# From a dense layer to attention: the norm between them on ScalarE, its transposes between two gate halves, and the values' transposes ahead of the scores

**Profile.** How to read it: one execution, slowest core, us unless ns; L and a number is a source line. 1 busy time by engine, 2 the same in 40 slices (tenths; PEclk the granted TensorE clock), 3 DMA queues, 4 the chain that set the end, 5 groups by cost and what they waited for, 6 DMA issues and landing times. The chain is left out here.

```text
span 3004.8 us, 38116 instructions
## 1 busy us (share of the span) xinstructions
PE 2953.7 (98%) x13984; PEld 2454.5 (82%) x13984; DVE 1812.8 (60%) x2581; ACT 1225.4 (41%) x2623; POOL 1140.3 (38%) x781
## 2 busy tenths in 40 slices
PE   7999999999999999999999999999999999999998
PEld 6787888888878888888888888788888888888887
DVE  6788533333589999999999999842222222222224
ACT  5555221221256666666666666731211121211212
POOL 5787332222234444444444444622322222232222
PEclk9999999999999999999999999999999999999999
DMA  3000110000132222222222222210010000010001
GB/s 131 1 22 22 45 43 22 21 22 7 45 94 63 71 60 70 61 66 65 60 74 74 70 61 68 84 63 22 22 42 22 21 22 22 21 39 25 1 1 56
DMA packets 61899, 135.39 MB, mean 45 GB/s; under 512 B 9233, under 2 KB 9617, under 8 KB 60561
## 3 DMA queue, kind: packets, MB, share of 16 engines
q1 hardware_dynamic: 61712, 132.95, 14.6%
HBM read 90.71 MB, written 8.65 MB: 33 GB/s over the span
## 5 line engine op out<-in xcount | busy, mean ns | idle before, releaser
L686 POOL TENSOR_TENSOR ffn_in_lo<-ffn_inner,ffn_in_hi 128x512 fp32r<-128x512 f32 x192 | 249.6, 1300 | 1079.2 <-ACT ffn_in_hi L682 1079.2
L682 ACT ACTIVATE ffn_in_hi<-ffn_inner 128x512 fp32r<-128x512 f32 x192 | 121.4, 632 | 533.9 <-DVE ffn_inner L698 355.4
L44 PE MATMUL S<-xT_hi,ffn_w_hi 128*128 128x512 f32 x768 | 299.2, 390 | 0.0
L46 PE MATMUL S<-xT_hi,ffn_w_lo 128*128 128x512 f32 x768 | 298.9, 389 | 0.0
L45 PE MATMUL S<-xT_lo,ffn_w_hi 128*128 128x512 f32 x768 | 298.8, 389 | 0.0
L698 DVE TENSOR_TENSOR ffn_inner<-B,ffn_gated 128x512 f32<-128x512 f32 x64 | 44.2, 691 | 296.4 <-PE B L46 275.9
L698 DVE TENSOR_TENSOR ffn_inner<-S,ffn_gated 128x512 f32<-128x512 f32 x64 | 44.2, 691 | 290.7 <-PE S L46 284.2
L1819 POOL TENSOR_TENSOR lag_rnorm<-lag_norm,minus_half 128x8 f32<-128x8 f32 x64 | 105.4, 1647 | 298.4 <-DVE lag_norm L2076 298.4
L44 PE MATMUL B<-xT_hi,lag_w_hi 128*128 128x512 f32 x512 | 206.3, 403 | 0.5 <-DVE lag_c L1870 0.5
L44 PE MATMUL A<-xT_hi,lag_w_hi 128*128 128x512 f32 x512 | 206.0, 402 | 0.0
L46 PE MATMUL A<-xT_hi,lag_w_lo 128*128 128x512 f32 x512 | 200.6, 392 | 0.0
(11 more groups left out here) (425 smaller groups left out, 8064.0 us busy)
## 6 DMA issues: line engine op xcount, KB each, us to landing
lag_raw<-in_head_weights SPq DMA_DIRECT2D x64, 256.0 KB, 4.5
lag_b_row<-lag_b_scratch SPq DMA_DIRECT2D x64, 256.0 KB, 3.3
lag_rot_q<-lag_r SPq DMA_DIRECT2D x128, 128.0 KB, 2.3
lag_rot_k<-lag_r SPq DMA_DIRECT2D x128, 128.0 KB, 2.4
ffn_raw<-in_expert_gate SPq DMA_DIRECT2D x16, 512.0 KB, 3.6
ffn_raw<-in_expert_up SPq DMA_DIRECT2D x16, 512.0 KB, 4.5
ffn_raw<-in_expert_down SPq DMA_DIRECT2D x16, 512.0 KB, 5.4
ffn_raw<-in_dense_gate SPq DMA_DIRECT2D x8, 512.0 KB, 3.6
```

Source lines behind the costliest of these rows:

```text
L44: pe.matmul(out, lh, rh, start=first and k == 0, stop=False)
L46: done = pe.matmul(out, ll, rh, start=False, stop=last and k == n - 1)
L682: act.activation(self.in_hi[t % 2][:, f, :], self.inner[f], ACT.Copy).then_inc(self.s_hhi, 1)
L686: pool.tensor_tensor(self.in_lo[t % 2][:, f, :], self.inner[f], f32(self.in_hi[t % 2][:, f, :]), ALU.subtract).then_inc(self.s_hlo, 1)
```

**Starting point.**

- median of three runs: 3005.43 us (3004.82 to 3006.68)
- the profiled execution: 3006.57 us, span 3004.8 us
- TensorE busy over the span: 2953.7 us (98%)
- VectorE, ScalarE, GpSimd busy: 60%, 41%, 38%
- TensorE busy, 900 to 1700 us (attention slots): 100%
- VectorE busy, 1100 to 1300 us (attention slots): 193.45 of 200 us
- TensorE busy, 775 to 900 us (the joint and the first slots): 117.87 of 125 us
- granted TensorE clock, 775 to 790 us, and 790 to 900 us: 0.89, and 1.00 of full speed

**Reference program.**

```python
# dense feed-forward part of the first layer, then its norm ("norm1")
h = silu(x @ Wg.T) * (x @ Wu.T)
x = layernorm(x + h @ Wd.T)
# attention of the second layer
q, k, v = (causal_dwconv(silu(x @ W)) for W in (Wq, Wk, Wv))
q, k = rotate(q), rotate(k)
q, k = q / norm(q), k / norm(k)
for s in range(4):
    out += (sum(q * lag(k, s)) * scale * sigmoid(lag(x @ Wa, s) * (x @ Wb))) * lag(v, s)
out = out * rsqrt(mean(out ** 2)) * norm_w * silu(x @ Wz)
x = layernorm(x + out @ Wout)
```

**Change tried.**

- `norm1` becomes the variant whose last pass runs on ScalarE (scale and bias in an activation); VectorE keeps the statistics, GpSimd the root and the product for the bias.
- In the last unit of the dense layer VectorE takes the statistics of a batch behind its sums; ScalarE's list is rewritten for the last two batches, with the normalisation between its splits. The last batch's statistics move ahead of the attention's first slot, its last pass into it, on ScalarE.
- TensorE makes the first batch's transposes between the two gate halves of the last batch, after the second batch's sums are done.
- In each slot of the attention the values' transposes move from the slot's end to the next slot, ahead of the scores; ScalarE's scaling of the values moves behind its second tap.
- The transposes of the last factor row move behind those of the squares.

```diff
-        norm1 = Norm(nc, ctx, "norm1", mem)
+        norm1 = ScalarNorm(nc, ctx, "norm1", mem, 2)
...
+                def turn_values(st):
+                    pe.wait_ge(s_cv, st.s * TAPS + TAPS)
+                    until(pe, s_osq, st.s)
+                    turn_tiles(T, cv, s_vt)
+
...
                 for u in range(1, UNITS):
                     for t in range(BATCH):
                         if u == UNITS - 1 and t == 2:
-                            turn1.turn(pe, 0, D, norm1.s_row,
-                                       free=lambda tt: pe.wait_ge(dense.s_acc, ((UNITS - 1) * BATCH + 1) * TPB + tt + 1))
-                        if t + 1 < BATCH:
+                            dense.gate_up(pe, u, t + 1, (0,))
+                            pe.wait_ge(dense.s_acc, (u * BATCH + 2) * TPB)
+                            turn1.turn(pe, 0, D, norm1.s_row)
+                            dense.gate_up(pe, u, t + 1, (1,))
+                        elif t + 1 < BATCH:
                             dense.gate_up(pe, u, t + 1)
...
                     if l1:
+                        turn_values(l1)
                         score(l1)
...
-                    if f.s == 1:
-                        factors.turn_row(pe, 3)
                     if l1:
                         mix(l1)
...
                     turn_tiles(S1, squares[0], s_nrm)
+                    if f.s == 1:
+                        factors.turn_row(pe, 3)
                     if l2:
                         out_projection(l2, (2, 3))
-                    pe.wait_ge(s_cv, f.s * TAPS + TAPS)
-                    until(pe, s_osq, f.s)
-                    turn_tiles(T, cv, s_vt)
...
+                step(dense, UNITS - 1, 2)
+                norm1.normalise(act, 0)
+                dense.silu(act, UNITS - 1, 3, 0)
+                dense.inner_hi(act, UNITS - 1, 3, 0)
+                turn1.high(act, 0)
+                norm1.normalise(act, 1)
+                dense.silu(act, UNITS - 1, 3, 1)
+                dense.inner_hi(act, UNITS - 1, 3, 1)
+                turn1.high(act, 1)
+                norm1.normalise(act, 2)
...
-                    if l1:
-                        normed_values(l1)
                     if f.s == END:
                         scale_rows(0, (0, 1))
                     act.wait_ge(s_a2, f.s + 1)
...
                     act.activation(c2, B, ACT.Copy, scale=weight(f, 1, TAPS)).then_inc(s_tap, 1)
+                    if l1:
+                        normed_values(l1)
...
                     if f.s == 0:
+                        norm1.normalise(act, 3)
...
-                        if u == UNITS - 1 and t > 1:
-                            turn1.low(dve, t - 2)
-                            dense.added(dve, u, t - 1)
-                            normed(norm1, t - 1)
-                        if t + 1 < BATCH:
+                        if u == UNITS - 1 and t == 2:
+                            dense.chunk(dve, u, 3, 0)
+                            turn1.low(dve, 0)
+                            dense.chunk(dve, u, 3, 1)
+                        elif u == UNITS - 1 and t == 3:
+                            turn1.low(dve, 1)
+                        elif t + 1 < BATCH:
                             chunks_of(dense, u, t + 1)
...
-                        if u == UNITS - 1 and t == 1:
-                            dense.added(dve, u, 0)
-                            normed(norm1, 0)
                         dense.add(dve, u, t)
+                        if u == UNITS - 1:
+                            dense.added(dve, u, t)
+                            norm1.statistics(dve, t)
```

More of the change, by code:

```diff
@@ L932, in layers @@
         route = Route(nc, ctx, expert_weight, a["temperature"], a["numbers"])
-        small("spacing", 136 - TPB * (6 + 2) - 4 * NTT)
+        small("spacing", 120 - TPB * (6 + 2) - 4 * NTT)
         with ExitStack() as room:
@@ L1341, in _ @@
                 out_projection(before_last, (0, 1))
+                turn_values(last_step)
                 score(last_step)
@@ L1555, in _ @@
                 for u in range(1, UNITS):
-                    for t in range(BATCH):
+                    for t in range(BATCH if u + 1 < UNITS else 2):
                         step(dense, u, t)
@@ L1564, in _ @@
                                 factors.split_hi(act)
-                        elif u == UNITS - 1 and t > 1:
-                            turn1.high(act, t - 2)
+                step(dense, UNITS - 1, 2)
[8 more added lines that the diff above has]
+                norm1.normalise(act, 2)
                 act.wait_ge(s_tables, 48)
@@ L1784, in _ @@
                     for t in range(BATCH):
+                        if u == UNITS - 1 and t == 3:
+                            norm1.root(pool, 0)
+                            norm1.root(pool, 1)
                         step(dense, u, t)
@@ L1791, in _ @@
                                 factors.split_lo(pool)
-                        if u == UNITS - 1 and t == 2:
-                            norm1.root(pool, 0)
-                            norm1.root(pool, 1)
                 norm1.root(pool, 2)
+                norm1.root(pool, 3)
                 pool.wait_ge(s_rotation, 32)
@@ L1811, in _ @@
                     pool.tensor_tensor(r2, c2, cos, ALU.mult).then_inc(s_cos, 1)
-                    if f.s == 0:
-                        norm1.root(pool, 3)
                     pool.wait_ge(s_sqr, f.s * 2 + 2)
@@ L1861, in chunks_of @@
                         layer.chunk(dve, u, t, f)
-                def normed(norm, g):
-                    norm.statistics(dve, g)
-                    norm.normalise(dve, g)
                 def tap(n, st, src, out, shift, done):
@@ L2049, in _ @@
                         factors.take(dve, 0, 0)
-                        dense.added(dve, UNITS - 1, BATCH - 1)
-                        normed(norm1, 3)
                     elif f.s == 1:
```

**Effect.** The edit hardly moved the run time (-0.36%).

The kernel after takes 2995.19 us (median of five runs, 2994.31 to 2996.86), the kernel before, run beside it, 3006.68 us (3004.82 to 3008.41). The ratio is 0.9964 with a 95% interval of 0.9954 to 0.9975, so the kernel after is 11.5 us faster (7.5 to 13.8). The profiled execution took 2994.31 us.

A forecast was written before the change was run, and what follows sets the result against it. TensorE was taken to set the pace, with VectorE close behind. From 3005.4 us, 7 us for the slots and 4 us for the joint were subtracted, giving 2994 us, range 2987 to 3002.

The forecast's parts named there:

- 7 us from the slots: Attention slots, first term: moving the values' four transposes ahead of the scores saves 0.11 us in each of 63 slots.
- 4 us from the joint: Joint of dense layer and attention, second term: TensorE's 2.8 and 2.0 us waits go, some returns; 4 us gain.
- Moving the norm's last pass to ScalarE is worth nothing in itself: Around the change: TensorE sets the pace, so taking the norm's last pass off VectorE alone gains nothing.
- The half gate covers a 2.0 us wait: Joint: the half gate ahead of the first transposes covers TensorE's 2.0 us idle time for a dense-layer sum.
- The first slot's 2.8 us wait moves into the next slot and dissolves: Attention's first slot: TensorE's 2.8 us idle time for the values' taps moves into the next slot.
- 0.11 us in each slot: Each slot: the values' four transposes cost 0.55 us alone, about 0.44 us ahead of the scores; 0.11 us saved.
- 20.2 us of VectorE's idle time over 57 slots: Slots: VectorE idles 0.35 us each ahead of the values' taps, more than the 0.11 us a slot should lose.
- the 0.4 us by which the scores came later: Rival, slots: later scores delay VectorE 0.4 us in each of 63; some 14 us loss, 3019 us; over 0.2% slower: 0.04.

**Why the total was right and its two terms were not.**

The forecast was 2994 us, 11 us less: 7 us from the slots and 4 us from the joint. The total came out (2995.19 us), but the split was the other way round: 7 to 8 us from the joint and about 3 us from the slots. That it fits is luck: the joint gave 3 to 4 us more than forecast and the slots 3 to 4 us less. The main cause of the gain is the joint between the dense layer and the attention, where TensorE no longer stops for sums and taps that stood behind the norm in VectorE's list: with everything changed but the values' transposes, which stayed at the slots' end (the norm's part, below), the kernel was 7.2 us faster (2998.62 against 3005.82 us) with slots no shorter than before.

**"Moving the norm's last pass to ScalarE is worth nothing in itself": wrong for the pass together with its new order.** VectorE is not full at the joint (busy 100.3 of 125 us between 775 and 900 us), but its list is in order. In the kernel before it normalised the first batch ahead of the sums that TensorE's transposes wait for. VectorE's timeline there (start us, us, engine, line, what, count, [idle before <- for whom]):

```profile
776.20 2.46 DVE L459 BATCH_NORM_STATS2 norm_stats<-x_tok 128x6 f32<-128x512 f32 x4
...
780.27 1.92 DVE L476 TENSOR_SCALAR x_tok<-x_tok,norm_mv,norm_rstd 128x512 f32<-128x512 f32 x4 [1.12 <-POOL norm_rstd L470]
782.10 0.68 DVE L710 TENSOR_TENSOR x_tok<-T,x_tok 128x512 f32<-128x512 f32 x1
```

The product in T, the first of four, had ended at 776.8 us in TensorE's timeline, but its sum starts at 782.10 us, behind statistics, root and normalisation. In the kernel after, the sums come first, and each waits for its own product alone. With the first transposes put back ahead of the gate product and all else as after, TensorE stopped for 0.8 us instead of 2.05. So VectorE's new list took off the larger part of the stop, and the half gate product ahead of the transposes the rest, worth 1.0 us by the trace. The last pass went to ScalarE and the statistics went behind the sums in the same kernels, so what either earns without the other stays open.

**The half gate covers a 2.0 us wait: right in direction, but the wait was under-priced.** Behind the 2.05 us stop the granted clock of TensorE stood at 0.50 between 785 and 787 us, its lower level of 1.2 GHz, and the matmuls between 786.03 and 787.74 us started 0.43 us apart instead of 0.23. From the last matmul ahead of the stop (780.49 us) to the first of the next gate product (785.46 us) and on to its seventh (788.07 us) 7.58 us pass; after the change, for the same transposes and six matmuls without a stop, the ordinary starts make 0.23 + 1.67 + 0.09 + 6 x 0.23 = 3.4 us. So the stop cost about 4.2 us: 2.2 us until the first transpose, 0.3 us while the transposes followed VectorE's sums one by one, and 1.7 us as clock, which is also what granted clocks of 0.88, 0.50 and 0.77 in the three stretches of 2 us from 783 us on come to. The clock's part was in reach beforehand: the granted clock of 0.89 between 775 and 790 us was in the profile before. The Trainium skill ("TensorE: Matmul & The Clock Gate", section "What's actually happening") says that the lower rate is the default and that activity releases it. By that, the traces agree in part: behind the stop of 2.05 us the granted clock was 0.50 and came back to 1.00 by 790 us while TensorE worked, but behind one of 2.79 us, 50 us later, it stayed at 1.00.

**The first slot's 2.8 us wait moves into the next slot and dissolves: half right.** With the values' transposes at the slots' end and all else changed the wait shrank to 1.2 us: VectorE no longer took statistics and normalised (2.46 and 2.89 us in the trace before) ahead of the taps, and stood idle 4.9 us for ScalarE's part of them instead. With the values' transposes moved and the norm as before, a wait of 2.3 us on the factor rows' copy behind the same taps took its place. Two smaller waits, which the forecast did not list, went as well. One of 1.3 us for ScalarE's squares shrank to 0.5 us with the norm's part and went with the values' transposes. One of 1.0 us ahead of the last factor row's transposes is gone in all kernels that have the norm's part and make these behind the squares' transposes; which of the two removed it was not run. The stop and its clock, some 4.2 us, and the first two slots' waits, 5.1 us before and 1.2 us after, make about 8 us, against 7.9 us in the joint of the two traces and a forecast of 4.

**0.11 us in each slot: the piece came true, the slot did not.** The mean start-to-start times of the pieces of a slot on TensorE, 41 slots between 1000 and 1700 us (differences of start times in the timelines):

| piece | before | after |
|---|---|---|
| output projection ahead of the values' transposes, or of A | 1.546 | 1.470 |
| values' transposes | 0.383 | 0.435 |
| projection A, the first | 2.819 | 2.745 |
| scores | 0.813 | 0.818 |
| the other output projection | 1.458 | 1.474 |
| projection A, the second | 2.751 | 2.743 |
| mixing | 0.832 | 0.856 |
| gate Z | 2.858 | 2.868 |
| the rest (B, two transposes) | 3.512 | 3.517 |
| slot | 16.97 | 16.93 |

The first three rows are the isolated transposes with their two changes of kind, from the three-part products to plain fp32 work and back: 4.748 against 4.650 us, 0.10 us saved against a forecast of 0.11. The other rows give back 0.05 us. Half of that is the mixing, and there it is VectorE's lag: TensorE's next product, gate Z, needs the third tap into bank B (`lag_c`). The timeline of PE and VectorE in such a slot of the kernel after:

```profile
1314.15 1.06 PE L1200 MATMUL O<-lag_prob,lag_values 128*128 128x131 f32 x8
1314.26 0.74 DVE L1880 SCALAR_TENSOR_TENSOR lag_c<-B,lag_conv,lag_c 128x509 f32<-128x509 f32 x1
...
1315.06 0.50 PE L44 MATMUL B<-xT_hi,lag_w_hi 128*128 128x512 f32 x1
```

The tap ends at 1315.00 us and Z starts at 1315.06, 0.91 us behind the mixing's start, where it is 0.82 us in slots where the tap is early. In 25 of the 41 slots the mixing took over 0.83 us with Z 0.05 us behind that tap, in the kernel before in 13 of 41. The forecast had set 20.2 us of VectorE's idle time over 57 slots, 0.35 us each, against the later scores; but that time came in 43 waits, so not every slot had it. So VectorE did come in, but with 0.02 us a slot and not with the 0.4 us by which the scores came later, and its waits for the scores came to 0.6 us in 57 slots. The other 0.03 us, slightly wider starts in Z and the output projection, have no wait in the profile, and their cause is left open.

Two runs measure the slots' term: with only the first step's values moved, or none, and the norm's part in place a slot is 16.984 us; with all moved it is 16.924 to 16.927 us, with or without the norm's part. That is 0.06 us a slot, some 3.6 us in 63 slots, of which the tail behind the last slot gives about 1 us back: from the last slot's squares to the end there are 1096.4 us with the transposes at the slots' end (three traces) and 1097.4 to 1098.2 us with them ahead of the scores (three traces). Within the last range the granted clock of the tail differs from one trace to the next: between 1905 and 1925 us it was 0.91 after the whole change and 1.00 with the first batch's transposes put back. The norm's part alone earned 7.2 us and the values' transposes alone 4.3 us, which adds up to the whole of 11.5 us.

**How the transposes save.** In the kernel before, the weight loads stood idle for 0.31 us ahead of the lone transposes in every slot. One such slot:

```profile
1314.21 0.39 PE L44 MATMUL OP<-lag_w_hi,lag_y_hi 128*128 128x512 f32 x1
1314.22 0.19 PEld L45 LDWEIGHTS OP<-lag_w_lo,lag_y_hi 128*128 128x128 f32 x1
...
1314.61 0.22 ACT L1455 ACTIVATION_READ_ACCUMULATOR T<-T,lag_rnorm 128x1 f32 x1
...
1314.94 0.42 PEld L1206 LDWEIGHTS T<-ident,lag_cv 128*128 128x128 f32 x4 [0.31 <-issue]
```

The profile names no releaser, but the transposes started 0.14 us behind the end of ScalarE's last sum of squares in each of 41 slots, while VectorE's last tap had ended 0.55 to 1.8 us ahead of them. Ahead of the scores that sum has ended 5.5 us before. The Trainium skill ("TensorE: Matmul & The Clock Gate", section "Step-by-step: what each phase is for") says that the next weights are loaded while a matmul is under way. By that, the trace agrees: the load at 1314.22 us ran under the matmul that had started at 1314.21 us. Ahead of the lone transposes the weight loads idled 17.7 us in 57 slots before, and not at all after. On TensorE's matmuls this wait was worth 0.08 us a slot (1.546 against 1.470 us) and the spared change of kind 0.07 us (2.819 against 2.745 us), less 0.05 us by which the four transposes take longer ahead of the scores than they did ahead of A (0.435 against 0.383 us).

**What to carry to other kernels.**

Price a stop of the pacing engine with what follows it: look at the granted clock in the few microseconds behind the stop, not only at the idle time, and look in each trace, as the length of the stop did not tell it here. An engine that has idle time can still hold up the chain, if its list puts slow work ahead of what others wait for; ask what stands in front of each awaited instruction. A gain of a tenth of a microsecond in each slot is only kept where the next engine has that much to spare in every slot, not on average.

**What was not expected of the hardware.**

A stop of TensorE of 2.05 us was followed by half clock and cost 1.7 us more by it, in the kernel before and again with the values' transposes moved alone; one of 0.8 us, with the same transposes behind it, left the clock at 1.00. But a stop of 2.79 us, 50 us later in the kernel before, left it at 1.00 too, and one of 2.3 us at that place, with the values' transposes moved alone, was followed by half clock and cost 3.4 us by it. What decides is left open. And a matmul that follows a change from plain fp32 transposes back to the three-part products starts the next one 0.32 us later (1315.36 and 1315.68 us in the kernel before) instead of 0.23 us; one such change less in each slot saved 0.07 us on TensorE.
